# Order of the key and query transfers, place of one copy and of filler matmuls in a kernel of three attentions and two convolutions

## The chip, the cores and the metric

One Trainium2 chip, 8 cores. The batch has 8 images and each core computes one of them from its own copy of the weights; the cores exchange nothing. The metric is the device time in microseconds of the slowest core. Engines are named TensorE (PE in rows), VectorE (DVE), ScalarE (ACT), GpSimd (POOL) and SyncE (SP); SPq is the DMA queue that SyncE fills.

## The reference

An image has 64 channels and 64 x 64 pixels, so N = 4096 positions. Four layers follow each other:

```
layer 0   xq = x fake-quantised to 8 bits
          q, k, v = 32-channel projections of xq (weights fake-quantised)
          z = softmax(q^T k) v^T, fake-quantised
          x = fake-quantised(xq + projection of z to 64 channels)
layer 1   q, k (32 channels), v (64 channels) = projections of x
          similarity = exp(-|q_n - k_m|^2 / (2 sigma^2))
          x = x + softmax(similarity) v^T, read back as (64, 64, 64) without a transpose
layer 2   two 3x3 convolutions of the signs of x with the signs of the weights,
          each with biases, PReLU and a residual
layer 3   f, g (8 channels), h (64 channels) = projections of x
          x = gamma * h softmax(f^T g) + x
```

The result must agree in float32 over 4096 x 4096 attention matrices, which are never stored whole.

## The kernel before

**Tiles and stages.** The positions are 4 blocks of 1024 queries (`BLOCKS`), a block two halves of 512. Keys go in 32 chunks of 128 (`CHUNKS`). One step of an attention is one chunk of keys against one block of queries: TensorE writes the scores into PSUM (`score`, L1079), ScalarE takes the exponential (L917; in layer 1 two exponentials, L912 and L892), TensorE multiplies with the values (`weigh`, L1132, in layer 0 `weigh_quarters`, L1108) into `ps_o`. The sums of the exponentials are split over GpSimd (L708), queues with accumulating DMAs (L726, L728), VectorE (L1548) and TensorE (L1145).

**The order of the work** is a list of slots worked out before the program is built. One slot is one step of an attention; START says in which slot each attention begins, and every engine runs through the same slots, doing for each what it has there: the step, the maxima of `MAXIMA[slot]`, the tasks of `TASKS`. TensorE does a task in its slot, ScalarE and GpSimd one slot later, VectorE two slots later. Inside a slot VectorE puts the slot's maxima on a list, does the tasks, then works off the list. `into(bank)` on TensorE waits until the last reader of a PSUM bank is done.

**Layer 0's start.** GpSimd quantises the image, block by block; TensorE projects queries and keys of a block (`project`, L951), ScalarE rounds them to float16 (`first_parts`, L797, tile `high`), VectorE writes what the rounding left off (`second_parts`, L1376, tile `low`). Queries and keys stand in `q` and `k` as three parts stacked over the partitions, so each of the 12 pieces of a block goes by its own DMA of 32 KB on SyncE's queue (L597 for `high`, L600 for `low`), block after block, high pieces ahead of low ones. Block 0 is placed by ScalarE and VectorE. `high` and `low` have two buffers each, so a block's rounding waits until the block two before is placed. One semaphore `placed` a block counts the 12 pieces.

**Wide maxima.** The first block of queries needs its row maxima ahead of the attention: 4 groups (one for each block of keys) of 8 (`wide_maximum`, L1204 to L1208). Each takes a pair of banks, in turn (0, 1), (2, 3) and (5, 6), the latter being `ps_m`. TensorE writes the difference of two score tiles into the second bank (two matmuls) and one tile into the first (one matmul); ScalarE applies Relu to the difference (`find_excess`, L868); VectorE adds and reduces (L1291). The groups stand in slots 4 to 7 and the value projections of blocks 1 to 3 (`transposed_values`, L980) in slots 5, 6 and 7, behind the maxima of their slot, in the banks 6, 5, 6. After the last maximum VectorE reduces once more (L1414), GpSimd splits the result in two float16 parts (L685 to L669), and TensorE turns them into rows (`as_rows`, L988). Ahead of these rows in layer 0 stand eight filler matmuls (`warm`, L944), which write a tile that nobody reads. Layer 3 has the same piece with two matmuls a maximum (L1200, L1208), without fillers.

**The end of an attention block.** `take_weighted` copies `ps_o` to `unnorm` (L617; on ScalarE in layers 0 and 3, on VectorE in layer 1), `invert` takes reciprocals of the sums (VectorE, L1508), `spread_inverses` spreads them over partitions (TensorE, L1176), `divide` multiplies (VectorE, L1518) and, in layer 1, writes the transposed `tab` (L1527), from which `mix_channels` (L999) starts layer 2. In the last block of layers 1 and 3 the denominators are closed ahead of the last two weighings. In layer 1's last block `spread_inverses` begins with eight fillers.

Of the kernel before, what the change touches and what calls it, by code (L numbers as in the profile page):

```python
# [26 lines left out]
F16 = mybir.dt.float16  # L27
# [7 lines left out]
D = 32  # L35
P = 128
HALF = 512
# [117 lines left out]
START = {0: 12}  # L155
# [55 lines left out]
def lay_out_start():  # L211
# [6 lines left out]
    lay_out_wide_maxima(0, (4, 5, 6, 7))  # L218
# [123 lines left out]
def program(nc, a_x, a_wall, a_fq, a_conv, a_convn, a_vec, a_cst, out):  # L342
    ctx = ExitStack()
    with ctx:
# [154 lines left out]
        placed = {L: [sem(f"placed_{L}_{j}") for j in range(BLOCKS)] for L in (0, 1)}  # L499
# [40 lines left out]
        def high_places(L, j):  # L540

            n = block_number(L, j) % 2
            return [(dst[row:row + D, pixels(j, t)], high[64 * t + D * i:64 * t + D * (i + 1), n, :])
                    for t in range(2) for i, dst, row in ((0, q[L], 0), (0, q[L], D), (1, k[L], 0), (1, k[L], 2 * D))]

        def low_places(L, j):

            n = block_number(L, j) % 2
            return [(dst[row:row + D, pixels(j, t)], low[64 * t + D * i:64 * t + D * (i + 1), n, :])
                    for t in range(2) for i, dst, row in ((0, q[L], 2 * D), (1, k[L], D))]  # L550
# [29 lines left out]
        def _(sp):  # L580
# [204 lines left out]
        def _(act):  # L785
# [3 lines left out]
            def first_parts(L, j, at):  # L789

                n = block_number(L, j)
                if n > 1:

                    before = block_before(L, j, 2)
                    act.wait_ge(placed[before[0]][before[1]], PLACED)
                act.wait_ge(proj_ready[L], j + 1)
                act.activation(high[:, n % 2, :], landing(at), ACT.Identity, bias=v(V_BQK[L])).then_inc(high_ready[L], 1)  # L797
                if (L, j) in PLACED_BY_ENGINES:
                    act.wait_ge(high_ready[L], j + 1)
                    for dst, src in high_places(L, j)[1::2]:  # L800
                        act_copy(dst, src).then_inc(placed[L][j], 16)
# [888 lines left out]
```

## Time and profile before

| what | value |
|---|---|
| runs of the kernel before | 819.09, 819.76, 877.15 us; median 819.76 |
| profiled execution | 818.13 us; span of its slowest core 816.2 us |
| spans of the eight cores | 813.0 to 816.2 us |
| TensorE, ScalarE, GpSimd, VectorE busy | 93%, 73%, 75%, 62% of the span |
| first attention | about 60 to 280 us |
| second attention | about 280 to 526 us |
| convolutions | about 530 to 559 us |
| third attention, its projections and maxima ahead of it | about 560 to 816 us |

Times in rows are microseconds from the start of the span on core 4, the slowest. A row of a timeline has the start, the length, the engine, the line of the kernel, the operation, the tiles written and read with their shapes, and how many instructions were merged into the row; behind it, in brackets, the idle time ahead of it and what ended it. Matmuls overlap: the length of one is longer than the distance to the next. PEclk is the clock granted to TensorE as a share of 2.4 GHz; 0.50 is 1.2 GHz.

### The profile page before, as it was taken

Reading aid. Unit: us, or ns where it says so; the run is one execution under the profiler, and the core shown is the slowest. Engines: PE = TensorE matmul, PEld = TensorE weight load, DVE = VectorE, ACT = ScalarE, POOL = GpSimd, SP = SyncE. Lnnn points to the kernel's source line nnn. Section 1 sums busy time; section 2 is a strip of 40 time slices with the busy share of each in tenths; the row PEclk is TensorE's granted clock in tenths of the full one; section 3 lists DMA queues with packets and bytes.
Section 4 is the critical chain, followed back from the end, with each engine's and each line's share of the span. In section 5 each row is a group of like instructions: output and inputs, shape, how many; then the busy total and the mean of one; then the engine's idle time right before and its main releaser. Section 6 shows DMA issues by size and latency. Waiting matters only on the chain.

```text
span 816.2 us, 13133 instructions; the slowest of 8 cores (813.0 to 816.2 us)
## 1 busy us (share of the span) xinstructions
PE 758.0 (93%) x4931; PEld 223.1 (27%) x4931; DVE 504.7 (62%) x742; ACT 596.8 (73%) x849; POOL 610.2 (75%) x420
## 2 busy tenths in 40 slices
PE   5889999999989889999999999988899989989997
PEld 2243333333333313221122221253232222222222
DVE  7779878877736665059340030188969879788362
ACT  1566665675687699999999999546857657657683
POOL 8708889779769776879889899642069788788595
PEclk9999999999999999999999999999979999999999
DMA  5104835836810000000000000000008638358242
GB/s 140 38 23 107 163 76 129 173 73 133 166 32 8 14 1 21 1 1 0 1 1 1 0 1 1 1 1 1 1 26 167 117 101 157 67 135 161 53 84 46
DMA packets 17632, 49.46 MB, mean 61 GB/s; under 512 B 3104, under 2 KB 5792, under 8 KB 17568
## 3 DMA queue, kind: packets, MB, share of 16 engines
q0 software_dynamic: 11520, 41.95, 24.9%
q1 hardware_dynamic: 6048, 6.67, 3.0%
q8 instruction: 39, 0.64, 0.3%
q14 instruction: 25, 0.20, 0.1%
HBM read 2.86 MB, written 1.05 MB: 5 GB/s over the span
## 4 chain that ended last, share of the span: by engine, by line
PE 58%; issue 12%; DVE 11%; ACT 9%; POOL 8%; DMA 1%; SPq 0%; ACTq 0%; DVEq 0%; POOLq 0%
PE ps_o L1132 20%; PE ps_s L1079 11%; PE ps_o L1108 9%; PE ps_m L1225 6%; POOL sum_p L708 6%; ACT probs L892 4%; PE ps_s L1225 3%; PE ps_d L1145 3%; ACT sim L912 2%; DVE sim L1291 2%; ACT probs L917 1%; DVE padded L557 1%; DVE maxes L1296 1%; PE ps_d L980 1%; PE ps_d L1176 1%
## 5 line engine op out<-in xcount | busy, mean ns | idle before, releaser
L708 POOL TENSOR_TENSOR sum_p<-sum_p,probs 128x1024 f32<-128x1024 f32 x171 | 428.3, 2505 | 36.8 <-ACT probs L917 17.7
L917 ACT ACTIVATE probs<-ps_s 128x512 f32<-128x512 f32 x512 | 276.9, 596 | 134.5 <-PE ps_s L1079 127.3
L1132 PE MATMUL ps_o<-probs,values 128*64 128x512 f32 x1024 | 279.1, 624 | 13.9 <-ACT probs L892 9.6
L1296 DVE TENSOR_REDUCE maxes<-ps_m 128x1 f32<-128x512 f32 x252 | 167.4, 685 | 30.9 <-PE ps_m L1225 27.5
L1079 PE MATMUL ps_s<-q,k 128*128 128x512 f16 x512 | 155.5, 384 | 4.5 <-ACT probs L917 2.9
L912 ACT ACTIVATE sim<-ps_s 128x1024 f32<-128x1024 f32 x128 | 130.1, 1094 | 7.3 <-PE ps_s L1079 7.2
L892 ACT ACTIVATE probs<-sim 128x2048 f32<-128x2048 f32 x64 | 126.8, 1982 | 2.0 <-POOL sum_p L708 1.9
L1296 DVE TENSOR_REDUCE maxes<-ps_s 128x1 f32<-128x512 f32 x132 | 90.7, 687 | 24.9 <-PE ps_s L1225 15.9
L1225 PE MATMUL ps_m<-k,q 96*128 96x512 f16 (+1 forms) x252 | 86.9, 394 | 3.3 <-DVE maxes L1296 2.8
L1108 PE MATMUL ps_o<-probs,values 128*32 128x256 f32 x1024 | 82.3, 393 | 0.3 <-ACT unnorm L787 0.3
L617 DVE COPY unnorm<-ps_o 128x512 f32<-128x512 f32 x4 | 2.8, 692 | 127.6 <-PE ps_d L1145 83.5
L1132 PEld LDWEIGHTS ps_o<-probs,values 128*64 128x64 f32 x1024 | 51.4, 135 | 101.2 <-issue 56.7
L728 POOL DMA_DIRECT2D sum_v<-probs x67 | 64.6, 972 | 16.1 <-ACT probs L917 12.9
L1079 PEld LDWEIGHTS ps_s<-q,k 128*128 128x128 f16 x512 | 36.9, 97 | 119.6 <-issue 44.0
L1548 DVE TENSOR_TENSOR sum_v<-sum_v,probs 128x1024 f32<-128x1024 f32 x26 | 51.1, 1964 | 24.5 <-ACT probs L917 15.8
L708 POOL TENSOR_TENSOR sum_p<-probs 128x1024 f32<-128x1024 f32 x12 | 29.3, 2445 | 49.3 <-ACT probs L917 34.2
L1079 PE MATMUL ps_s<-k,q 32*128 32x512 f16 x256 | 52.0, 395 | 1.2 <-ACT probs L917 1.2
L1225 PE MATMUL ps_s<-k,q 96*128 96x512 f16 (+1 forms) x132 | 51.6, 391 | 0.8 <-DVE maxes L1296 0.6
L1225 PEld LDWEIGHTS ps_m<-k,q 96*128 96x128 f16 (+1 forms) x252 | 20.9, 94 | 75.5 <-DVE maxes L1296 66.3
L685 POOL TENSOR_SCALAR own<-own 128x8 f32<-128x8 f32 x8 | 3.7, 466 | 48.2 <-DVE own L1414 48.2
L1108 PEld LDWEIGHTS ps_o<-probs,values 128*32 128x32 f32 x1024 | 20.3, 108 | 52.4 <-issue 38.7
L1291 DVE CUSTOM_DVE_ANT_0 sim<-ps_s,sim 128x512 f32<-128x512 f32 x44 | 29.0, 688 | 8.9 <-ACT sim L868 8.3
(222 smaller groups left out, 732.0 us busy)
## 6 DMA issues: line engine op xcount, KB each, us to landing
sum_v<-probs POOLq DMA_DIRECT2D x80, 512.0 KB, 4.6
xin<-in_x SPq DMA_DIRECT2D x4, 256.0 KB, 7.6
out<-x SPq DMA_DIRECT2D x4, 256.0 KB, 3.4
q<-high SPq DMA_DIRECT2D x28, 32.0 KB, 1.9
k<-high SPq DMA_DIRECT2D x28, 32.0 KB, 1.9
x<-in_convn SPq DMA_DIRECT2D x1, 576.0 KB, 8.6
q<-low SPq DMA_DIRECT2D x14, 32.0 KB, 2.1
k<-low SPq DMA_DIRECT2D x14, 32.0 KB, 2.4
```

The costliest lines, as they stand in the source:

```text
L708: tt(total[:, :], other, probs_of(L, g), ALU.add).then_inc(pool_sum[L], 1)
L728: pool.dma_start(total, probs_of(L, g), accum_op=ALU.add).then_inc(queue_sum[L][chain], 16)
L892: act.activation(probs[:, to:to + 2, :], sim[:, at:at + 2, :], ACT.Exp).then_inc(probs_ready[1], 1)
L912: act.activation(sim[:, g % 4, :], s_tile(g), ACT.Exp).then_inc(sim_ready, 1)
L917: act.activation(probs_of(L, g)[:, bank(t)], landing(score_bank(L, g, t)), ACT.Exp)\
L1079: mm = pe.matmul(ps_s[:, at, :], keys, queries, start=True, stop=True)
L1108: mm = pe.matmul(ps_o[D * a:D * (a + 1), col:col + width], left, right[:, a * width:(a + 1) * width], start=(c == 0 and n == 0), stop=(las ...
L1132: mm = pe.matmul(ps_o[half(t), :], values[L][:, c, :], probs_of(L, g)[:, bank(t)], start=(c == 0), stop=(c == CHUNKS - 1))
L1225: pe.matmul(landing(at), left, right, start=True, stop=True).then_inc(max_ready[L], 1)
L1291: dve.tensor_tensor_reduce(excess(i), landing(pair_banks(i)[0]), excess(i), 1.0, LEAST, ALU.add, ALU.max, maxes[:, at:at + 1]).then_inc(ma ...
L1296: dve.tensor_reduce(maxes[:, at:at + 1], landing(max_bank(L, i)), AX.X, ALU.max).then_inc(max_taken[L], 1)
L1548: tt(total, other, probs_of(L, g), ALU.add).then_inc(vector_sum[L], 1)
```

## The change

It has four pieces. The first attention starts one slot later and its wide maxima stand in slots 5 to 8 (the tasks stay where they are). The 12 transfers of a block in layer 0 become two sets of six, all keys of blocks 1 to 3 ahead of all queries, with a semaphore for each set; who needs only keys waits only for keys. The rounded parts of layer 0's last block go into the space of `x1`, which is not in use then, so that its rounding waits for nothing; block 2 still waits for block 0. In the second attention the copy of the last block's `ps_o` is on ScalarE, and the eight fillers ahead of the spreading go. The eight fillers ahead of the rows of maxima stand in layer 3 too.

```diff
-START = {0: 12}
+START = {0: 13}
...
-    lay_out_wide_maxima(0, (4, 5, 6, 7))
+    lay_out_wide_maxima(0, (5, 6, 7, 8))
...
+        keys_placed = [sem(f"keys_placed_{j}") for j in range(BLOCKS)]
+        queries_placed = [sem(f"queries_placed_{j}") for j in range(BLOCKS)]
...
+        def high_of(L, j):
+            if L == 0 and j == BLOCKS - 1:
+                return x1[:, bank(j)].bitcast(F16)[:, 0:HALF]
+            return high[:, block_number(L, j) % 2, :]
+        def low_of(L, j):
+            if L == 0 and j == BLOCKS - 1:
+                return x1[:, bank(j)].bitcast(F16)[:, HALF:BLOCK]
+            return low[:, block_number(L, j) % 2, :]
...
+        def wait_for_buffer(eng, L, j):
+            if L == 0:
+                if j == 2:
+                    eng.wait_ge(keys_placed[0], PLACED)
+                return
+            if j >= 2:
+                eng.wait_ge(placed[j - 2], PLACED)
+            else:
+                eng.wait_ge(keys_placed[2 - j], PLACED // 2)
+                eng.wait_ge(queries_placed[2 - j], PLACED // 2)
...
-            for L in (0, 1):
-                for j in range(BLOCKS):
-                    if (L, j) in PLACED_BY_ENGINES:
-                        continue
-                    sp.wait_ge(high_ready[L], j + 1)
-                    for dst, src in high_places(L, j):
-                        sp.dma_start(dst, src).then_inc(placed[L][j], 16)
-                    sp.wait_ge(low_ready[L], j + 1)
-                    for dst, src in low_places(L, j):
-                        sp.dma_start(dst, src).then_inc(placed[L][j], 16)
+            for kind, landed in ((1, keys_placed), (0, queries_placed)):
+                for j in range(1, BLOCKS):
+                    sp.wait_ge(high_ready[0], j + 1)
+                    for dst, src in high_places(0, j, (kind,)):
+                        sp.dma_start(dst, src).then_inc(landed[j], 16)
+                    sp.wait_ge(low_ready[0], j + 1)
+                    for dst, src in low_places(0, j, (kind,)):
+                        sp.dma_start(dst, src).then_inc(landed[j], 16)
...
-                for L in (0, 3):
+                for L in (0, 3) if slot < START[1] + (BLOCKS - 1) * CHUNKS + WEIGH_LAG[1] else LAYERS:
                     take_weighted(act, act_copy, slot, L)
...
+            def wait_for_keys(L, j):
+                if L == 1:
+                    pe.wait_ge(placed[j], PLACED)
+                else:
+                    pe.wait_ge(keys_placed[j], PLACED // 2 if j else PLACED)
...
+                if L == 0 and j and c == 0:
+                    pe.wait_ge(queries_placed[j], PLACED // 2)
...
             def spread_inverses(L, j):
-                if L == 1 and j == BLOCKS - 1:
-                    warm(8, 2)
                 into(SPARE)
...
+                if L == 0 and i == 0:
+                    pe.wait_ge(queries_placed[j], PLACED // 2)
...
-                    if L == 0 and j == 0:
+                    if j == 0:
                         warm(8, SUMS)
...
-                take_weighted(dve, dve.tensor_copy, slot, 1)
+                if slot < START[1] + (BLOCKS - 1) * CHUNKS + WEIGH_LAG[1]:
+                    take_weighted(dve, dve.tensor_copy, slot, 1)
```

Layer 1's transfers keep their order and the semaphores `placed`.

## Rows read from the trace of the kernel before

**Rows 1.** The page, chain that ended last: share of the span by engine.

```profile
PE 58%; issue 12%; DVE 11%; ACT 9%; POOL 8%; DMA 1%; SPq 0%; ACTq 0%; DVEq 0%; POOLq 0%
```

**Rows 2.** Windows of core 4: us, busy (x) by engine, PEclk, DMA share, GB/s.

```profile
520.00:560.00 40.00, 34.39 (x324) 18.04 (x324) 28.21 (x40) 16.32 (x18) 13.22 (x13) 1.00 0.01 1
...
592.00:602.00 10.00, 8.43 (x34) 3.09 (x35) 6.25 (x10) 3.15 (x6) 5.04 (x5) 0.50 0.00 0
```

**Rows 3.** Timeline, TensorE, start: start us, us, line, tiles, count [idle before].

```profile
29.14 0.39 PE L1204 MATMUL ps_s<-k,q 128*128 128x512 f16 x1
...
49.95 1.10 PE L980 MATMUL ps_m<-wall,xq 128*128 128x64 f32 x8 [1.31 <-DVE maxes L1291]
...
50.89 0.38 PE L1204 MATMUL ps_s<-k,q 128*128 128x512 f16 x1
...
55.42 0.38 PE L1204 MATMUL ps_s<-k,q 128*128 128x512 f16 x1
...
58.74 0.41 PE L988 MATMUL ps_d<-ident,own_parts 128*32 128x128 f16 x8
```

**Rows 4.** Timeline, ScalarE, the same stretch.

```profile
31.24 0.69 ACT L797 ACTIVATE high<-ps_o,vec 128x512 f16<-128x512 f32 x1 [5.13 <-DMA k<-low]
...
51.09 0.38 ACT L787 ACTIVATE values<-ps_m 128x256 f32<-128x256 f32 x1 [2.04 <-PE ps_m L980]
...
51.52 1.25 ACT L868 ACTIVATE sim<-ps_s 128x512 f32<-128x512 f32 x2
```

**Rows 5.** Timeline, VectorE, the same stretch.

```profile
52.26 0.69 DVE L1291 CUSTOM_DVE_ANT_0 sim<-ps_s,sim 128x512 f32<-128x512 f32 x1 [2.37 <-ACT sim L868]
...
56.79 0.69 DVE L1291 CUSTOM_DVE_ANT_0 sim<-ps_s,sim 128x512 f32<-128x512 f32 x1
```

**Rows 6.** Timeline, SyncE's DMA queue, the same stretch.

```profile
29.38 0.59 SPq L600 DMA_DIRECT2D k<-low  x1
```

**Rows 7.** Timeline, TensorE, end of the second attention.

```profile
524.03 1.94 PE L1132 MATMUL ps_o<-probs,values 128*64 128x512 f32 x8
```

**Rows 8.** Timeline, VectorE, end of the second attention.

```profile
526.12 0.69 DVE L617 COPY unnorm<-ps_o 128x512 f32<-128x512 f32 x1 [44.07 <-PE ps_o L1132]
...
526.72 1.75 DVE L1508 RECIPROCAL inverses<-ps_d 128x256 f32<-128x256 f32 x1
...
529.73 0.69 DVE L1518 TENSOR_TENSOR zt<-unnorm,ps_d 128x512 f32<-128x512 f32 x1 [1.26 <-PE ps_d L1176]
```

**Rows 9.** Timeline, ScalarE, behind the second attention.

```profile
536.00 1.05 ACT L787 ACTIVATE padded<-padded 64x1024 bf16<-64x1024 bf16 x1 [13.57 <-DVE padded L557]
```

**Rows 10.** Timeline, TensorE, end of the third attention.

```profile
809.16 1.94 PE L1132 MATMUL ps_o<-probs,values 128*64 128x512 f32 x8
```

**Rows 11.** Timeline, VectorE, end of the third attention.

```profile
812.31 0.69 DVE L1518 TENSOR_TENSOR zt<-unnorm,ps_d 128x512 f32<-128x512 f32 x1 [1.26 <-PE ps_d L1176]
```

**Rows 12.** Timeline, TensorE, convolutions and start of the third attention.

```profile
552.99 1.51 PE L1013 MATMUL ps_s<-padded,conv_w 128*64 128x512 bf16 x12 [1.28 <-ACT padded L787]
...
592.91 0.62 PE L988 MATMUL ps_m<-ident,own_parts 128*32 128x128 f16 x8 [2.65 <-POOL own_parts L669]
...
598.09 1.97 PE L1132 MATMUL ps_o<-probs,values 128*64 128x512 f32 x4
...
600.53 1.98 PE L980 MATMUL ps_d<-wall,x 128*128 128x128 f32 x8
...
602.44 0.39 PE L1079 MATMUL ps_s<-k,q 32*128 32x512 f16 x2
```

**Rows 13.** Windows of cores 4 and 5, columns as in rows 2.

```profile
core 4: us, PE busy (x) PEld busy (x) DVE busy (x) ACT busy (x) POOL busy (x), PEclk, DMA share, GB/s
724.00:728.00 4.00, 3.60 (x14) 0.88 (x16) 2.88 (x6) 1.32 (x3) 3.01 (x2) 0.64 0.95 213
...
core 5: us, PE busy (x) PEld busy (x) DVE busy (x) ACT busy (x) POOL busy (x), PEclk, DMA share, GB/s
724.00:728.00 4.00, 4.00 (x28) 0.90 (x24) 3.89 (x7) 2.66 (x6) 3.12 (x3) 1.00 0.99 207
```

More of the change, by code:

```diff
@@ L498, in program @@
         tile_ready = sem("tile_ready")
-        placed = {L: [sem(f"placed_{L}_{j}") for j in range(BLOCKS)] for L in (0, 1)}
+        placed = [sem(f"placed_1_{j}") for j in range(BLOCKS)]
+        keys_placed = [sem(f"keys_placed_{j}") for j in range(BLOCKS)]
+        queries_placed = [sem(f"queries_placed_{j}") for j in range(BLOCKS)]
         v_ready = sems("v_ready")
@@ L538, in program, with high_places, low_places @@
         xm_ready = sem("xm_ready")
[L540 to L550, printed above, removed]
+        def high_of(L, j):
[6 more added lines that the diff above has]
+            return low[:, block_number(L, j) % 2, :]
+        def high_places(L, j, kinds=(0, 1)):
+            return [((q, k)[i][L][row:row + D, pixels(j, t)], high_of(L, j)[64 * t + D * i:64 * t + D * (i + 1), :])
+                    for t in range(2) for i in kinds for row in ((0, D), (0, 2 * D))[i]]
+        def low_places(L, j, kinds=(0, 1)):
+            return [((q, k)[i][L][row:row + D, pixels(j, t)], low_of(L, j)[64 * t + D * i:64 * t + D * (i + 1), :])
+                    for t in range(2) for i, row in ((0, 2 * D), (1, D)) if i in kinds]
+        def wait_for_buffer(eng, L, j):
[8 more added lines that the diff above has]
+                eng.wait_ge(queries_placed[2 - j], PLACED // 2)
         def half_of_signs(eng, i, j, t):
@@ L589, in _ @@
             sp.dma_start(conv_whole, a_convn).then_inc(conv_loaded, 16)
-            for L in (0, 1):
-                for j in range(BLOCKS):
-                    if (L, j) in PLACED_BY_ENGINES:
-                        continue
-                    sp.wait_ge(high_ready[L], j + 1)
-                    for dst, src in high_places(L, j):
-                        sp.dma_start(dst, src).then_inc(placed[L][j], 16)
-                    sp.wait_ge(low_ready[L], j + 1)
-                    for dst, src in low_places(L, j):
-                        sp.dma_start(dst, src).then_inc(placed[L][j], 16)
+            for kind, landed in ((1, keys_placed), (0, queries_placed)):
[6 more added lines that the diff above has]
+                        sp.dma_start(dst, src).then_inc(landed[j], 16)
+            for j in range(BLOCKS):
+                sp.wait_ge(high_ready[1], j + 1)
+                for dst, src in high_places(1, j):
+                    sp.dma_start(dst, src).then_inc(placed[j], 16)
+                sp.wait_ge(low_ready[1], j + 1)
+                for dst, src in low_places(1, j):
+                    sp.dma_start(dst, src).then_inc(placed[j], 16)
             for j in range(BLOCKS):
@@ L789, in first_parts @@
             def first_parts(L, j, at):
[L791 to L795, printed above, removed]
+                wait_for_buffer(act, L, j)
                 act.wait_ge(proj_ready[L], j + 1)
-                act.activation(high[:, n % 2, :], landing(at), ACT.Identity, bias=v(V_BQK[L])).then_inc(high_ready[L], 1)
+                act.activation(high_of(L, j), landing(at), ACT.Identity, bias=v(V_BQK[L])).then_inc(high_ready[L], 1)
                 if (L, j) in PLACED_BY_ENGINES:
@@ L800, in first_parts @@
                     for dst, src in high_places(L, j)[1::2]:
-                        act_copy(dst, src).then_inc(placed[L][j], 16)
+                        act_copy(dst, src).then_inc(keys_placed[j], 16)
             def round_tiles(j, at):
@@ L1065, in score @@
                     else:
-                        pe.wait_ge(placed[L][c // QCHUNKS], PLACED)
+                        wait_for_keys(L, c // QCHUNKS)
                     if L == 1 and c:
@@ L1193, in wide_maximum @@
                     else:
-                        pe.wait_ge(placed[L][keys], PLACED)
+                        wait_for_keys(0, keys)
                 if i == 0:
```

14 lines of the change are left out of this document (6 added, 8 removed).

## The prediction

> **What bounds the kernel now.** I read the page first. Its chain by engine gives TensorE 58% of the span and no other engine more than 11% [rows 1]: a change pays only where TensorE waits, or where its clock is low. So I then asked for the busy time by stage and looked for stretches where TensorE is idle or its granted clock is under 1.00, and read the timelines of the engines there. The change touches three such places.
>
> First, the start of the first attention. Thirty-two wide maxima (three matmuls on TensorE, one Relu on ScalarE, one reduction on VectorE each) run from 29.14 to about 57.5 us. They are a pipeline with one pace: seven of them take TensorE from 50.89 to 55.42, so 0.647 us each and 0.216 a matmul [rows 3]. The least time would be 32 x 0.647 = 20.7 plus the three value projections laid between them, 0.94 each (49.95 to 50.89), so about 23.5 us; it takes 26.9 to the end of the last one (55.42 + 0.65 - 29.14). About 3.4 us are stalls. One begins on ScalarE: the rounding of the last block's projection, whose matmuls stand right ahead of the first maximum on TensorE and so end by 29.2 [rows 3], starts only at 31.24, released by a DMA of the second block's keys [rows 4]: with two buffers it must wait for the block two before.
>
> Second, the end of the second attention: the last two weighings start at 524.03 and end at 525.97; then VectorE copies (0.69), takes the reciprocal (1.75), TensorE spreads it, and the division starts at 529.73 [rows 7, 8]. Everything in the convolutions waits for that division.
>
> Third, the start of the third attention: TensorE is idle 2.65 us until 592.91 [rows 12], and its granted clock over the ten us from 592 is 0.50, the lower level, 1.2 GHz [rows 2].
>
> I sum against the profiled execution: 816.2 us span, 818.13 device time, 1.6 under the median of the three runs shown, 819.76. The differences are then set on that median.
>
> **Part 1, keys first and a buffer of its own for the last block.** No arithmetic is added or removed. START 12 to 13 and the maxima's slots 5 to 8 move the maxima one slot behind everything else: on VectorE the low parts of blocks 2 and 3 now come ahead of the maxima, and on TensorE each value projection comes one group of eight maxima earlier. The 36 DMAs of this layer are the same, in another order: 18 for keys, then 18 for queries. One issue takes SyncE 0.59 us [rows 6]. Block 1's last key still goes out near 29, block 3's behind 12 more issues, near 37, landing near 39; the maxima that read block 3's keys run after 49. The 18 queries follow until 37 + 18 x 0.6 = 48, about where the queue ends now; their first reader runs behind 58. So the queue is hidden, with about 10 us to spare; without that cover TensorE would wait at those maxima one for one.
>
> The new times of the pipeline, with the hand-overs of now: TensorE's start of a maximum to ScalarE's 0.63 (50.89 to 51.52), to VectorE's 1.37 (50.89 to 52.26), VectorE 0.69 [rows 3 to 5].
> - ScalarE rounds block 3 at 29.25 in place of 31.24, VectorE's low part follows (30.0 to 30.7), and its first maximum starts near 30.7. TensorE need not wait at the fourth (its first bank is free near 31.4, wanted at 31.5). Maxima 0 to 7: 29.14 to 34.3.
> - The first value projection now stands here: 1.1 us to its last result, 0.38 for ScalarE's copy [rows 3, 4]. The ninth maximum uses the bank that it fills (ps_m's second), so TensorE waits for that copy: next start 34.3 + 1.1 + 0.4 + 0.1 = 35.9. That is 0.65 worse than now, a new wait.
> - Maxima 8 to 15 to 41.1. The second projection needs ps_m's first bank, freed by maximum 14, which starts at 35.9 + 6 x 0.647 = 39.8: 39.8 + 1.37 + 0.69 + 0.1 = 41.95. Then 0.94: 42.9. Now it waits for the very last of its group, with everything drained.
> - Maxima 16 to 23 start at 42.9 and the last at 47.4; the third projection's bank is free with ScalarE's Relu of it, 47.4 + 0.63 + 0.60 + 0.1 = 48.75, and 0.94 more is 49.7.
> - Maxima 24 to 31: the last starts at 49.7 + 7 x 0.647 = 54.2, against 55.42.
>
> So 1.2 us come off, not the 2 of the stall on ScalarE: two projections still stop TensorE, and the third, laid behind the last maximum now, comes on the path. The rows of the maxima, 58.74, come at 57.5; the eight fillers ahead of them (8 x 0.216 = 1.7) end at 56.6, still in time. Bounds: a loss of 0.65, if the new wait comes and no stall goes; a gain of 3.4, if no stop is left (last maximum at 29.14 + 31 x 0.647 + 3 x 0.94 = 52.0). I take 1.2, near the middle, because the banks name the stops one by one. The waits that are added (TensorE on keys and queries, the second layer's first roundings on both) find their semaphores long reached; behind SyncE's queue stand the second layer's transfers, which are 200 us away.
>
> **Part 2, the copy on ScalarE.** ScalarE has nothing for 13.57 us until 536.0 [rows 9]. VectorE's reciprocal needs only the denominators, whose matmuls end as the last weighings begin, so it runs beside them, and the copy beside the spreading. Eight fillers (1.7 us) go; they lay beside the reciprocal, and TensorE no longer idles there. The third attention already ends this way: with the copy on ScalarE and no fillers there, and from its two weighings at 809.16 to the division at 812.31 are 3.15 us [rows 10, 11]. Here the same piece takes 529.73 - 524.03 = 5.70 [rows 7, 8]. The gain is 2.55 us; behind it the tab writes, the mixing and all that follows simply move, and the eight fillers ahead of the mixing stay. Bounds: 1.75, if only the reciprocal left the path and ScalarE's copy took as long as VectorE's did, and 2.55, since the spreading can't begin before the weighings end.
>
> **Part 3, eight fillers at the third's rows.** They start when the last wide maximum ends (592.91 - 2.65 = 590.3), last 1.7 and end near 592.0; the rows wait for GpSimd until 592.9 [rows 12]. So they delay nothing at the upper clock, and the idle time before the rows falls from 2.65 to 0.9. In the convolutions gaps of 1.28 [rows 12] leave the granted clock at 1.00 over 40 us [rows 2]. If it holds here too, the piece from 592.91 to the fourth score at 602.44 goes at 2.4 GHz: rows 0.62 to the 0.41 of the first layer (0.2) [rows 3, 12]; the first score's hand-over 0.2; two maxima before the first weighing 0.3; that weighing 1.97 to half of 1.94 (0.9, by issue) [rows 7, 12]; the maximum behind it 0.2; the value projection 1.98 to about 1.1 (0.9). Sum 2.7 us. VectorE's maxima and ScalarE's exponentials, at their own pace, keep the rest. Afterwards TensorE sets the pace at the upper clock as now, so 2.7 stays to the end. Bounds: a loss of 0.9, if the clock is down before the fillers (8 x 0.43 = 3.5, until 593.8); a gain of 4.2, half of the 8.43 us that TensorE is busy in the ten at the lower clock [rows 2]. I take 2.7, the sum of the pieces.
>
> Here a page can be set beside the trace. On cores 4 and 5 the same piece of the program, 724 to 728, ran at 0.64 and 1.00 [rows 13]: the same waits don't always bring the clock down. The Trainium skill (TensorE: Matmul & The Clock Gate, Part 1: The HAM clock gate) says that the monitor behind this clock runs free of the program and that the point of change differs between runs for that reason; the trace agrees, by these two cores. By that rule the fillers make a fall less likely and can't exclude it: with the fall, 816.0; without, 813.3.
>
> **Sum.** 1.2 + 2.55 + 2.7 = 6.45; 818.13 - 6.45 = 811.7 in the profiled execution's terms, and 819.76 - 6.45 = 813.3 on the median.
>
> **Rivals.**
> - The clock falls at the third's start all the same (0.22). For it: sparse matmuls between 593 and 597, waiting for VectorE and ScalarE, and cores that differ [rows 13]. Against: 0.9 idle is under the 1.28 that left it alone. It gives 819.76 - 1.2 - 2.55 = 816.0.
> - The projections' stops eat part 1 (0.09): they hang on which bank is free when, and one more stop of 1 us undoes the gain. It gives 819.76 - 5.25 = 814.5.
> - Another low stretch goes (0.05): a stretch such as core 4's at 724 costs 4 x (1 - 0.64) = 1.4 us [rows 13], and all work moves in time; one gone gives 811.9.
> - Slower (0.04): without the eight fillers at the second attention's end, TensorE's clock falls to 1.2 GHz for the convolutions. At the third's start ten us at that clock cost 2.7; the 30 us from 530 to 560 would cost 8.1: 819.76 - 6.45 + 8.1 = 821.4. It decides from an idle time of TensorE behind 526 beyond the 1.28 seen harmless; I reckon with 0.5 there.
>
> **How the numbers follow.** The forecast has 0.6, with a range of its own of 811.8 to 814.8. The rest is as above. A range of 809.8 to 818.0 takes in the clock's fall, part 1 at nothing on top of it (817.2), and one low stretch less; outside stay the slower case and all three parts at their lower ends at once (819.76 + 0.65 - 1.75 + 0.9 = 819.6). Two per cent, about what a measurement of this kernel tells from no change, is 16 us, over twice the sum: within it 0.96, faster and slower beyond it 0.02 each.
>
> **What would show it.** Right: ScalarE rounds block 3 near 29.3; the last wide maximum starts on TensorE near 54.2 and the rows near 57.5; the second attention's division 3.15 us behind its last weighings' start; the granted clock 1.00 through the third's start, its fourth score some 6.8 us behind its rows (9.5 now). Wrong: TensorE waiting at a maximum for a DMA of keys, a granted clock of 0.50 behind the new fillers, or in the convolutions.

## The result and the profile after

The changed kernel takes 815.7 us (median of 5 runs, 814.96 at the lowest) against 819.34 for the kernel before, measured beside it. The ratio is 0.9944 with a 95% interval of 0.9928 to 0.9961: faster by about half a per cent, within 2% of no change. One run of each kernel lay over 860 us; it is among the five of the median and in no ratio.

Lines of the kernel moved by 20 to 35; its slowest core in the profiled execution is now core 1 (813.8 us), while the rows of before are core 4's, so distances are compared and not times of day.

**The start.** TensorE's timeline:

```profile
29.45 0.39 PE L1235 MATMUL ps_s<-k,q 128*128 128x512 f16 x1
...
34.64 1.00 PE L1004 MATMUL ps_m<-wall,xq 128*128 128x64 f32 x8
36.12 0.39 PE L1235 MATMUL ps_m<-k,q 128*128 128x512 f16 x1 [0.48 <-ACT values L815]
...
42.14 1.10 PE L1004 MATMUL ps_m<-wall,xq 128*128 128x64 f32 x8 [0.67 <-DVE maxes L1324]
...
48.89 1.10 PE L1004 MATMUL ps_m<-wall,xq 128*128 128x64 f32 x8 [0.47 <-ACT sim L892]
...
54.37 0.38 PE L1235 MATMUL ps_s<-k,q 128*128 128x512 f16 x1
...
57.67 0.41 PE L1012 MATMUL ps_d<-ident,own_parts 128*32 128x128 f16 x8 [0.77 <-POOL own_parts L697]
```

From the first wide maximum to the rows of the maxima it is 57.67 - 29.45 = 28.22 us, 29.60 before [rows 3]. The three stops are there as idle times with their causes: 0.48 ahead of the ninth maximum, for ScalarE's copy of the projected values; 0.67 ahead of the second projection, for VectorE's maximum; 0.47 ahead of the third, for ScalarE's Relu. ScalarE's timeline shows what made room for them:

```profile
29.55 0.69 ACT L821 ACTIVATE x<-ps_o,vec 128x512 f16<-128x512 f32 x1 [3.14 <-PE ps_o L975]
```

The last block is rounded 0.1 us behind the first wide maximum's start, where it was 2.1 behind [rows 3, 4], and it waits for its matmuls and no longer for a DMA.

**The end of the second attention**, on TensorE, VectorE and ScalarE:

```profile
522.27 1.94 PE L1165 MATMUL ps_o<-probs,values 128*64 128x512 f32 x8
524.28 1.08 PE L1207 MATMUL ps_d<-inverses,cst 128*64 128x256 f32 x8
```

```profile
522.47 1.76 DVE L1539 RECIPROCAL inverses<-ps_d 128x256 f32<-128x256 f32 x1 [42.15 <-issue]
525.48 0.69 DVE L1549 TENSOR_TENSOR zt<-unnorm,ps_d 128x512 f32<-128x512 f32 x1 [1.26 <-PE ps_d L1207]
```

```profile
524.32 0.60 ACT L815 ACTIVATE unnorm<-ps_o 128x512 f32<-128x512 f32 x1 [3.59 <-PE ps_o L1165]
```

The reciprocal stands beside the weighings, ScalarE's copy beside the spreading. From the weighings' start to the division: 525.48 - 522.27 = 3.21 us; before it was 5.70 [rows 7, 8], and 3.15 in the third attention [rows 10, 11].

**The third attention's start**, TensorE's timeline and windows (columns as in rows 2):

```profile
586.25 1.89 PE L968 MATMUL ps_o<-filler 128*128 128x512 f16 x8 [0.27 <-ACT sim L892]
588.54 0.41 PE L1012 MATMUL ps_m<-ident,own_parts 128*32 128x128 f16 x8 [0.40 <-POOL own_parts L697]
...
593.34 1.98 PE L1165 MATMUL ps_o<-probs,values 128*64 128x512 f32 x4
...
595.78 2.08 PE L1004 MATMUL ps_d<-wall,x 128*128 128x128 f32 x8
597.79 0.61 PE L1112 MATMUL ps_s<-k,q 32*128 32x512 f16 x2
```

```profile
586.00:591.00 5.00, 3.60 (x23) 1.35 (x23) 3.49 (x11) 0.71 (x2) 0.65 (x3) 1.00 0.00 0
591.00:601.00 10.00, 9.83 (x33) 3.32 (x35) 5.05 (x9) 4.27 (x10) 5.96 (x3) 0.50 0.00 0
```

The eight fillers stand ahead of the rows and the idle time there is 0.40, not 2.65 [rows 12]. The rows run at the upper clock. But from 591 to 601 the granted clock is 0.50 all the same: the weighing takes 1.98 and the projection 2.08 (1.97 and 1.98 before [rows 12]), and the fourth score comes 597.79 - 588.54 = 9.25 us behind the rows, 9.53 before.

The page's chain by engine has moved too:

```profile
PE 54%; issue 16%; POOL 13%; DVE 8%; ACT 7%; DMA 1%; SPq 0%; ACTq 0%; POOLq 0%; DVEq 0%
```

GpSimd holds 13% of the chain, 8% before [rows 1], and TensorE 54%.

**All cores.** One core's span hangs on where its clock happened to fall. The table therefore gives distances between landmarks of the profiled executions, each a mean over the eight cores, worked out from timelines such as those above. "Start" runs from the first wide maximum to the first score; "division" from the end of the second attention's last weighing to its division; "fourth score" from the third attention's rows to its fourth score; "first block" from there to ScalarE's copy of the first block's output; "second" and "third" are the blocks behind it, copy to copy. The last column is the timed ratio with its interval, or the time in us where a kernel ran once.

| kernel | start | division | fourth score | first block | second | third | ratio |
|---|---|---|---|---|---|---|---|
| before | 31.30 | 3.75 | 9.45 | 49.97 | 55.01 | 53.79 | 1 |
| changed | 29.94 | 1.27 | 8.99 | 50.98 | 54.65 | 54.28 | 0.9944 [0.9928, 0.9961] |
| third part alone | 31.17 | 3.75 | 9.24 | 51.03 | 54.45 | 53.95 | 1.0012 [0.9998, 1.0026] |
| second part alone | 31.31 | 1.27 | 9.32 | 49.39 | 55.39 | 54.17 | 0.9942 [0.9921, 0.9962] |
| first part alone | 29.95 | 3.75 | 9.56 | 49.59 | 55.38 | 54.12 | 0.9983 [0.9966, 1.0000] |
| changed, third part undone | 29.94 | 1.26 | 9.34 | 49.38 | 55.37 | 54.15 | 0.9934 [0.9912, 0.9956] |
| changed, seven fillers more | 29.95 | 1.27 | 7.38 | 49.66 | 54.26 | 54.26 | 0.9923 [0.9897, 0.9950] |
| changed, only those seven | 30.15 | 1.27 | 10.69 | 50.37 | 54.24 | 54.45 | 817.41, one run |
| changed, twelve fillers ahead | 29.95 | 1.26 | 8.69 | 50.84 | 54.66 | 53.84 | 816.3, one run |
| slots alone | 31.80 | 3.75 | 9.55 | 50.22 | 54.63 | 54.12 | 820.5, one run |
| changed, transfers block by block | 29.95 | 1.27 | 8.90 | 50.75 | 54.82 | 54.00 | 814.95, one run |
| changed, projections in free banks | 27.63 | 1.27 | 9.03 | 51.25 | 54.45 | 54.10 | 0.9916 [0.9889, 0.9942] |
| banks and seven fillers | 27.63 | 1.27 | 7.37 | 49.94 | 54.66 | 54.23 | 0.9890 [0.9869, 0.9910] |
| the same and fillers in two waits | 27.62 | 1.27 | 7.37 | 49.91 | 53.87 | 53.11 | 0.9851 [0.9827, 0.9876] |

So the change gives 1.36 us at the start, 2.48 at the division and 0.46 at the fourth score, and loses 1.01 in the block behind it: 3.29 together. The two blocks behind that change by -0.36 and +0.49, and the medians of the two kernels differ by 3.6.

### The profile page after: what moved, and what is told of

It reads as the page before. It is cut to its first block, busy times and chain, and to the rows that moved or that the text cites. A ratio compares the mean times of both kernels' runs of the same rounds, so it can differ in the third digit from the quotient of the medians.

```text
span 813.8 us, 13136 instructions; the slowest of 8 cores (809.5 to 813.8 us)
## 1 busy us (share of the span) xinstructions
PE 758.6 (93%) x4931; PEld 223.3 (27%) x4931; DVE 503.5 (62%) x741; ACT 598.0 (73%) x850; POOL 609.5 (75%) x420
## 4 chain that ended last, share of the span: by engine, by line
PE 54%; issue 16%; POOL 13%; DVE 8%; ACT 7%; DMA 1%; SPq 0%; ACTq 0%; POOLq 0%; DVEq 0%
PE ps_o L1165 18%; PE ps_s L1112 10%; PE ps_o L1141 8%; POOL sum_p L736 7%; PE ps_m L1258 6%; PE ps_s L1258 3%; PE ps_d L1178 3%; ACT probs L916 3%; DVE sim L1324 2%; ACT sim L936 2%; ACT probs L941 1%; DVE padded L581 1%; DVE maxes L1329 1%; PE ps_d L1004 1%; POOL sum_v L756 1%
## 5 line engine op out<-in xcount | busy, mean ns | idle before, releaser
L1539 DVE RECIPROCAL inverses<-ps_d 128x256 f32<-128x256 f32 x8 | 14.0, 1754 | 62.5 <-issue 42.1
```

## The experiments

### Each part alone

The third part alone, in the kernel before:

```diff
-                    if L == 0 and j == 0:
+                    if j == 0:
                         warm(8, SUMS)
```

> The kernel before with part 3 alone: eight fillers ahead of the third attention's rows. Theory A (the thin work of the third's first steps, where TensorE waits for VectorE and ScalarE, brings the clock down whatever stands ahead of the rows): the granted clock still falls to 0.50 within some 6 us behind the rows on all or nearly all cores, the fourth score comes about 9 us behind the rows (9.4 in the kernel before, mean of the cores), and the time is within 1 us of the kernel before (ratio 0.999 to 1.001). Theory B (the prediction's: the idle 2.65 us ahead of the rows brings it down, so the fillers cure it when they stand alone): clock 1.00, fourth score 6.8 us behind the rows, time 2.7 us less (ratio 0.9967).

Measured: on every core the clock falls, 2.7 to 4.4 us behind the rows; the fourth score comes at 9.24, and the ratio is 1.0012. Theory A holds for the clock and the score; it allowed a ratio up to 1.001, which lies inside the interval of 0.9998 to 1.0026. The prediction's reason, theory B, falls: 2.7 us aren't there. The first block becomes 1.06 us longer (49.97 to 51.03), which eats the 0.21 at the fourth score. The mean of its "start" is pulled by two cores (29.51 and 31.88; the others 31.31 to 31.34), though the edit touches nothing there. On the core with 31.88 the granted clock is 0.50 from 29.7 us on, just as its maxima run.

The second part alone:

```diff
-                for L in (0, 3):
+                for L in (0, 3) if slot < START[1] + (BLOCKS - 1) * CHUNKS + WEIGH_LAG[1] else LAYERS:
                     take_weighted(act, act_copy, slot, L)
...
-                if L == 1 and j == BLOCKS - 1:
-                    warm(8, 2)
...
-                take_weighted(dve, dve.tensor_copy, slot, 1)
+                if slot < START[1] + (BLOCKS - 1) * CHUNKS + WEIGH_LAG[1]:
+                    take_weighted(dve, dve.tensor_copy, slot, 1)
```

> The kernel before with part 2 alone: the second attention's last copy on ScalarE, its eight fillers gone. Theory A: division 1.27 us behind the end of the last weighing (3.76 before), 2.5 us less in all (ratio 0.997). Rival: the lower clock or a GpSimd backlog in the third attention takes the 2.5 us back, so that the division comes early and the time stays within 0.5 us.

Measured: the division at 1.27 us on every core, as expected, and a ratio of 0.9942, as low as that of the whole change. The time fell by more than the 2.5 us of the part (an interval of 0.9921 to 0.9962 is 3.1 to 6.5 us); the excess has no place in the landmarks, which give 2.48 there, 0.13 up to the fourth score and 0.58 in the first block, and take back 0.38 in each of the two blocks behind. Most of it is a matter of which core is slowest. Over the runs that count, the mean of the eight spans fell from 815.29 to 812.06 us, by 3.2, and the span of the slowest core, which is what is timed, from 818.13 to 813.14, by 5.0.

The first part alone, which is the changed kernel with the two others undone:

```diff
+                if L == 1 and j == BLOCKS - 1:
+                    warm(8, 2)
...
-                    if j == 0:
+                    if L == 0 and j == 0:
...
-                if slot < START[1] + (BLOCKS - 1) * CHUNKS + WEIGH_LAG[1]:
-                    take_weighted(dve, dve.tensor_copy, slot, 1)
+                take_weighted(dve, dve.tensor_copy, slot, 1)
```

> The kernel before with part 1 alone: keys ahead of queries, own buffer for the last block, maxima one slot later. Theory A: from the first wide maximum on TensorE to the first score 29.94 us on every core (31.32 before), 1.4 us less in all (ratio 0.9983). Rival: the gain at the start is lost where TensorE waits for other engines in the first attention, so that the first weighed block's copy comes no earlier; then 0.

Measured: 29.95 on every core (29.94 to 29.96) and a ratio of 0.9983, both as theory A said.

### What the third part does to the clock

Seven fillers more, behind the rows, where TensorE waits for VectorE's maxima and ScalarE's exponentials:

```diff
                 for of in MAXIMA[slot][:1]:
                     maximum(*of)
+                if slot == START[3] - 1:
+                    warm(3, SUMS)
...
                 for of in MAXIMA[slot][1:]:
                     maximum(*of)
+                if slot in (START[3], START[3] + 1):
+                    warm(2, SUMS)
```

> The changed kernel with seven fillers more among the third attention's first steps: three behind the first maximum ahead of the first score, two each behind the first and second step's maxima, in the output bank that the first weighing clears. Theory A (thin work brings the clock down): the granted clock stays 1.00 at the third's start, the fourth score comes about 6.8 us behind the rows (9.0 in the changed kernel, mean of the cores), and the time is 2 to 4 us under the changed kernel, 811.5 to 813.5, less what GpSimd, near its own limit ahead of the block's end, takes back (0.6 us). Rival C (the clock falls for another reason, as the 32-row matmuls or the float32 ones): fall as before and 0.5 to 1 us more time for the fillers.

Measured: 813.22 us, ratio 0.9923. TensorE's timeline on its slowest core, and the 20 us from 586 and the 2.60 us from the rows on in both kernels, each on its slowest core:

```profile
590.15 0.41 PE L1012 MATMUL ps_m<-ident,own_parts 128*32 128x128 f16 x8 [0.40 <-POOL own_parts L697]
...
590.81 0.82 PE L968 MATMUL ps_o<-filler 128*128 128x512 f16 x3
...
592.34 0.61 PE L968 MATMUL ps_o<-filler 128*128 128x512 f16 x2
...
594.25 0.60 PE L968 MATMUL ps_o<-filler 128*128 128x512 f16 x2
...
595.11 1.08 PE L1165 MATMUL ps_o<-probs,values 128*64 128x512 f32 x4
...
597.53 0.39 PE L1112 MATMUL ps_s<-k,q 32*128 32x512 f16 x2
```

```profile
core 7: us, PE busy (x) PEld busy (x) DVE busy (x) ACT busy (x) POOL busy (x), PEclk, DMA share, GB/s
586.00:606.00 20.00, 19.05 (x106) 6.33 (x106) 15.38 (x31) 11.25 (x22) 11.78 (x9) 1.00 0.03 13
...
590.10:592.70 2.60, 2.55 (x19) 0.92 (x19) 1.99 (x4) 0.57 (x2) 0.00 (x0) 1.00 0.00 0
```

```profile
core 1: us, PE busy (x) PEld busy (x) DVE busy (x) ACT busy (x) POOL busy (x), PEclk, DMA share, GB/s
586.00:606.00 20.00, 18.43 (x82) 6.39 (x82) 12.37 (x24) 7.84 (x16) 10.63 (x8) 0.74 0.02 7
...
588.50:591.10 2.60, 1.72 (x15) 0.64 (x15) 2.02 (x4) 0.59 (x2) 0.00 (x0) 1.00 0.00 0
```

Granted clock 1.00 against 0.74 (0.74 to 0.83 on the eight cores of the changed kernel, 1.00 on all eight here). In the 2.60 us from the rows on TensorE is busy 2.55 with these fillers and 1.72 in the changed kernel, where the clock falls at their end. The weighing takes 1.08 and not 1.98, the fourth score comes at 7.38 on every core, and the first block is back at 49.66. Theory A holds, rival C falls. The forecast of 6.8 was short by 0.6; the seven fillers take about 1.5 us (7 x 0.216), and not all of it fits into the waits.

The changed kernel without its eight fillers ahead of the rows:

```diff
-                    if j == 0:
+                    if L == 0 and j == 0:
                         warm(8, SUMS)
```

> The changed kernel with part 3 undone (no fillers ahead of the third attention's rows), parts 1 and 2 kept. Theory A (the fillers only move the low stretch later in the program, where it lies on float32 weighings): fourth score about 9.4 us behind the rows, the first block's copy 49.4 us behind that score (50.98 in the changed kernel), and the time 0.5 to 1.5 us under the changed kernel, 814.2 to 815.2. Rival: the fillers are worth what the fourth score gained, 0.45 us, and the time is that much more, 816.2.

Measured: 814.49 us, fourth score 9.34, first block 49.38. By landmarks theory A holds: the fillers gain 0.35 at the score and lose 1.60 in the first block. In the second block they gain 0.72, since only four of the eight cores have a low stretch (a time at a granted clock of 0.50) there and all eight have one without the fillers; the third adds 0.13 of loss, so 0.66 is lost over the three blocks. By ratio, 0.9934 against 0.9944 with overlapping intervals, the two kernels aren't told apart. The mean of the eight spans says more: in the four runs of this kernel it is 810.8 to 811.2 us, in the four of the changed kernel 811.6 to 813.1. The two sets were measured apart, so the difference of about 1.1 us is a sign and no proof.

The other way round, only the seven later fillers:

```diff
-                    if j == 0:
+                    if L == 0 and j == 0:
                         warm(8, SUMS)
...
+                if slot == START[3] - 1:
+                    warm(3, SUMS)
...
+                if slot in (START[3], START[3] + 1):
+                    warm(2, SUMS)
```

> The changed kernel with the seven later fillers among the third's first steps and without the eight ahead of the rows. Theory A in its narrow form (only the thin work behind the rows matters): clock 1.00 on all cores, fourth score 7.4 us behind the rows as with both. In its wide form (the idle 2.65 us ahead of the rows and the thin work behind them are one stretch, and both have to be filled): the clock falls within 2 us of the rows on most cores, as in the kernel before, and the fourth score comes about 9.5 us behind the rows or later.

```profile
590.53 0.41 PE L1012 MATMUL ps_m<-ident,own_parts 128*32 128x128 f16 x8 [2.65 <-POOL own_parts L697]
...
591.19 0.82 PE L968 MATMUL ps_o<-filler 128*128 128x512 f16 x3
...
596.35 1.98 PE L1165 MATMUL ps_o<-probs,values 128*64 128x512 f32 x4
```

On core 6, its slowest, TensorE is idle 2.65 us ahead of the rows, and the first weighing takes 1.98. The clock falls on all cores, 0.9 us ahead of the rows to 2.1 behind them, and the fourth score comes at 10.69, where the same kernel without any filler there has it at 9.34: fillers at the lower clock only stand in the way. The wide form holds: idle time and thin work are one stretch, and each half must be filled for the other to help.

Twelve fillers ahead of the rows, none behind:

```diff
-                        warm(8, SUMS)
+                        warm(12 if L else 8, SUMS)
```

> The changed kernel with twelve fillers in place of eight ahead of the third attention's rows, so that TensorE is busy until GpSimd's parts are there (0.4 us idle in the changed kernel). Theory A (the thin work behind the rows decides): the clock falls as in the changed kernel, 2 to 5.5 us behind the rows, for 6.8 or 10.2 us, fourth score about 9 us behind the rows. Rival: the 0.4 us left idle is what brings it down; then 1.00 and 6.8 to 7.4 us.

Here the cores part (windows of two of them, 586 to 606):

```profile
core 4: us, PE busy (x) PEld busy (x) DVE busy (x) ACT busy (x) POOL busy (x), PEclk, DMA share, GB/s
586.00:606.00 20.00, 18.61 (x112) 6.19 (x111) 15.32 (x25) 11.54 (x23) 14.92 (x11) 1.00 0.11 45
...
core 5: us, PE busy (x) PEld busy (x) DVE busy (x) ACT busy (x) POOL busy (x), PEclk, DMA share, GB/s
586.00:606.00 20.00, 18.82 (x87) 6.36 (x85) 11.37 (x20) 7.73 (x15) 10.68 (x8) 0.74 0.04 16
```

TensorE's idle time ahead of the rows is gone on all eight cores (0.40 in the changed kernel). Core 4 keeps the clock and has its fourth score at 7.00; the other seven lose it, with 8.36 to 9.25. So the thin work alone, with no idle time ahead of the rows, brings the clock down on most cores but not on each: theory A holds, with one core of eight against it.

### What the first part is made of

The slots alone, in the kernel before:

```diff
-START = {0: 12}
+START = {0: 13}
...
-    lay_out_wide_maxima(0, (4, 5, 6, 7))
+    lay_out_wide_maxima(0, (5, 6, 7, 8))
```

> The kernel before with START 13 and the wide maxima in slots 5 to 8 alone: transfers and buffers as before. Theory (the buffer of its own is what makes part 1): ScalarE still rounds the last block only when block 1 is placed, near 31.2, and VectorE's low part of it now stands ahead of the first maximum, which starts at 32.6 or later; from the first wide maximum to the first score 30.9 to 31.9 us, no gain over the kernel before (31.32). Rival (the order of the maxima and projections is what makes it): 29.9 to 30.3.

```profile
31.48 0.69 ACT L797 ACTIVATE high<-ps_o,vec 128x512 f16<-128x512 f32 x1 [5.12 <-DMA k<-low]
```

On core 5, its slowest, ScalarE's rounding of the last block waits for the DMA of block 1's keys as before, and the start takes 31.80 us on the mean of the cores, half a microsecond more than before. The slots gain nothing without the buffer.

The transfers in their old order, in the changed kernel:

```diff
-            for kind, landed in ((1, keys_placed), (0, queries_placed)):
-                for j in range(1, BLOCKS):
-                    sp.wait_ge(high_ready[0], j + 1)
+            both = ((0, queries_placed), (1, keys_placed))
+            for j in range(1, BLOCKS):
+                sp.wait_ge(high_ready[0], j + 1)
+                for kind, landed in both:
                     for dst, src in high_places(0, j, (kind,)):
                         sp.dma_start(dst, src).then_inc(landed[j], 16)
-                    sp.wait_ge(low_ready[0], j + 1)
+                sp.wait_ge(low_ready[0], j + 1)
+                for kind, landed in both:
                     for dst, src in low_places(0, j, (kind,)):
                         sp.dma_start(dst, src).then_inc(landed[j], 16)
```

> The changed kernel with the transfers in the order of before, block by block, queries and keys together; slots, buffer and separate semaphores kept. Theory (the order of the transfers is hidden): block 3's last key piece goes out near 45 and lands near 47, the maxima that read it start near 49.8, so the first score still comes 29.94 us behind the first wide maximum. Rival (keys first is what makes part 1): TensorE waits at the maxima of blocks 2 or 3 for a DMA, 30.5 or more.

```profile
43.85 1.20 SPq L623 DMA_DIRECT2D k<-x  x2
```

The last key pieces leave SyncE's queue from 43.85 on core 3 and land 1.9 us behind their issue, the maxima that read them start at 49.40, and the start takes 29.95. "Keys first" is worth nothing here: the buffer is what makes part 1, in slots that put VectorE's low parts first. The buffer in the slots of before wasn't run, so what it gives by itself is open.

The value projections in banks that no maximum uses:

```diff
-        lay(at, "v", 0, j, None, MAX_BANK + j % 2)
+        lay(at, "v", 0, j, None, (MAX_BANK, SPARE, SUMS, SPARE)[j])
```

> The changed kernel with the value projections of blocks 1 to 3 in ps_d, ps_o and ps_d in place of ps_m's banks. Theory A (the prediction's for part 1: each projection's stop hangs on its bank, 0.48, 0.67 and 0.47 us of idle TensorE in the changed kernel): the idle times ahead of the projections and of the ninth maximum go, the first score comes 27.9 to 28.4 us behind the first wide maximum (29.94), 1.6 to 2.0 us less in all. Rival: the pace of ScalarE and VectorE, about 0.65 us a maximum as TensorE's own, takes it back, as the value copies stand between the Relus on ScalarE: 0.5 us or less.

```profile
28.29 0.39 PE L1235 MATMUL ps_s<-k,q 128*128 128x512 f16 x1
...
33.48 1.00 PE L1004 MATMUL ps_d<-wall,xq 128*128 128x64 f32 x8
34.32 0.38 PE L1235 MATMUL ps_m<-k,q 128*128 128x512 f16 x1
...
54.20 0.41 PE L1012 MATMUL ps_d<-ident,own_parts 128*32 128x128 f16 x8 [0.78 <-POOL own_parts L697]
```

On core 6 the ninth maximum (34.32) follows the first projection (33.48) without an idle time. The start takes 27.63 on every core, 2.31 under the changed kernel; the forecast was 1.6 to 2.0, and the rival's 0.5 falls. The three stops show 1.62 us of idle time on TensorE and cost 2.31. That the pipeline drains at a stop and has to fill again would explain the rest; no run separates it. With keys needed some 2 us earlier the order of the transfers may matter again; that was not tried.

### Both, and one wait more

> The changed kernel with both: value projections in the free banks, and the seven later fillers in the third attention. If the two gains are independent, the time is that of the seven fillers (813.2) less 1.6 to 2.0, so 811 to 812 (ratio to the kernel before 0.990). Rival: GpSimd, near its own limit in the first attention too, or a low stretch of the clock at another place of the slowest core, takes the bank gain back: 813.

Its edit is that of the seven fillers and that of the banks together. Measured: 810.75 us, ratio 0.9890, just below the 811 to 812 that independence asked for; start 27.63, fourth score 7.37. Neither gain takes from the other.

To it, three fillers each in two slots of the second and third block of the third attention, into the bank of the next score:

```diff
+                if slot in [divide_slot(3, j) + n for j in range(BLOCKS - 2) for n in (0, 1)]:
+                    warm(3, score_bank(3, slot + 1 - START[3], 0))
                 for of in MAXIMA[slot][1:]:
                     maximum(*of)
```

> The faster version (free banks, seven later fillers) with three fillers each in two slots of the third attention's second and third block, where TensorE waits 1.4 us for VectorE's division and the clock falls for 3.4 us on many cores (second block 53.9 or 55.4 us long, third 52.9 or 54.3 and more). Theory A (the same mechanism): fillers in that wait keep the clock, blocks of 53.9 and 53.0 on all cores, 1 to 2 us less, 809 to 810. Rival: the fillers find no idle time in one of the two slots and cost 0.65 us a block, or the falls stay; 811 to 812.

```profile
712.02 0.82 PE L968 MATMUL ps_s<-filler 128*128 128x512 f16 x3
...
714.10 0.82 PE L968 MATMUL ps_s<-filler 128*128 128x512 f16 x3
```

```profile
core 5: us, PE busy (x) PEld busy (x) DVE busy (x) ACT busy (x) POOL busy (x), PEclk, DMA share, GB/s
708.00:724.00 16.00, 15.12 (x86) 3.66 (x86) 14.83 (x20) 9.77 (x18) 14.41 (x11) 1.00 0.59 155
```

The clock stays at 1.00 through the wait for VectorE's division; the second block takes 53.87 (53.86 to 53.87) and the third 53.11 on average, 54.66 and 54.23 without these fillers. 807.9 us, ratio 0.9851: below both kernels by intervals that don't touch theirs.

## Why the prediction was right and where it was not

The time, 815.7, lies in the range of 809.8 to 818.0, and not where the forecast had its own range, 811.8 to 814.8. It is close to the first rival's time, 816.0: the clock falls at the third's start all the same. That it came so close is in part luck. The rival put the third part at nothing and the others at 1.2 and 2.55; by landmarks they gave 1.36 and 2.48, and the third took 0.55 away (0.46 at the score, less 1.01 in the block behind). The sums were also set on a median of 819.76, and the result's is 819.34.

**Part 1** held, stop by stop, each within 0.2 us. The forecast gain was 1.2, the measured 1.36. The new wait at the ninth maximum came as the bank said, and so did the stops of the second and third projection. The hidden transfers are shown to be hidden, by the run with the old order.

**Part 2** held: 2.55 forecast, 2.48 measured, with the third attention's end as its model. The slower rival, a clock that falls in the convolutions, did not come: the granted clock is 1.00 on all eight cores from 526 to 580, with an idle time of TensorE of 0.50 ahead of the mixing, the 0.5 that was reckoned with.

**Part 3 failed**, in the sentence that gaps of 1.28 left the clock alone in the convolutions and that 0.9 would do so here. That compared one idle time with another. The convolutions fill the time between their gaps (TensorE is busy 34.39 of 40 us [rows 2]); here the rows are followed by some 5 us in which TensorE does a matmul, waits for VectorE or ScalarE, and does another (busy 1.72 of the 2.60 us ahead of the fall on core 1). The prediction named these sparse matmuls, but only for its first rival, at 0.22. The gap ahead of the rows shrank to 0.4 (less than the forecast 0.9, since the fillers start 0.27 late and take 1.89, not 1.7), and the clock fell a few microseconds later. The seven later fillers show it: they leave every dependence as it was, fill only that thin stretch, and the clock stays on all eight cores. The 2.7 us became 0.46 at the fourth score. Most of the 2.7 were there to be had: with both sets of fillers the piece takes 7.38 and not 9.45, which is 2.07 less.

The term's lower bound, a loss of 0.9, was meant for a clock already down ahead of the fillers; the loss that came has another cause. A fall that comes later lies on other work. In the kernel before, more of the low stretch covers time in which TensorE waits anyway; in the changed one more of it covers weighings in which TensorE is always busy, so the first block takes 1.01 us longer, and 1.60 longer than the kernel without the third part.

The eight cores of a kernel run the same program and differ in where the low stretch lies, so they show what its place costs. In the kernel without the third part it ends ahead of the fourth score on seven cores, whose first block takes 49.14 to 49.15 us; on the eighth it goes on for 4.0 us behind the score, and the block takes 50.97. In the kernel before, four cores with nothing of it behind the score take 49.29 to 49.30, and the four with 1.7 to 4.1 us take 50.07 to 51.13. In the changed kernel two cores have next to nothing of it there (49.71 and 49.77), and six have 1.5 to 4.3 us (50.61 to 52.09).

The two cores with 49.71 and 49.77 are still longer than the 49.29 of before. This second piece of the loss, some 0.45 us, goes with a wait for GpSimd. The split of the next block's maxima stands behind its sums, and TensorE's rows wait for it; GpSimd's timeline and TensorE's on core 1, and TensorE's on core 4 of the kernel before:

```profile
637.45 3.15 POOL L736 TENSOR_TENSOR sum_p<-sum_p,probs 128x1024 f32<-128x1024 f32 x1
639.78 0.97 POOL L713 TENSOR_SCALAR own<-own 128x8 f32<-128x8 f32 x1
```

```profile
641.50 0.41 PE L1012 MATMUL ps_m<-ident,own_parts 128*32 128x128 f16 x8 [1.37 <-POOL own_parts L697]
```

```profile
643.94 0.41 PE L988 MATMUL ps_m<-ident,own_parts 128*32 128x128 f16 x8 [0.82 <-DVE maxes L1296]
```

The idle time ahead of these rows is 0.82 us on all eight cores of the kernel before, and of the one without the third part, and ends with VectorE's maximum. In the changed kernel it is 1.36 to 1.39 on seven cores and ends with GpSimd. On the eighth it is 0.82; that core has 4.3 us of low clock behind the score and takes 51.10 us, where three with 4.0 to 4.3 take 51.55 to 52.09. The wait is part of the 13% that GpSimd has of the chain. So of the block's 1.01, about 0.45 goes with this wait, and the other 0.56 with the place of the low stretch. Why GpSimd comes later there is open.

One reading of the prediction was inexact and did no harm. It set cores 4 and 5 side by side at 724 to 728 [rows 13] as the same piece of the program; core 5 was 1.7 us ahead there. The wait that stands ahead of the low stretch ends at 724.20 on core 4, after 1.40 us; on core 5 it ends at 722.50, after 1.39, and there the clock stays at 1.00 behind it.

The Trainium skill (TensorE: Matmul & The Clock Gate, Part 1: The HAM clock gate) was cited for a monitor that runs free of the program. The runs agree: with the same program the twelve fillers left one core at 1.00 and seven low, the first block of the changed kernel takes between 49.71 and 52.09 on the eight cores, and the clock falls 2.3 to 5.4 us behind the rows. The chance of 0.6 for a clock that holds rested on the gap alone and was too high.

## What to carry to other kernels

In this kernel TensorE's clock was lost to a stretch, not to a gap: look at how thin its work is for some microseconds on both sides of an idle time, and fill all of it or none, since fillers that only moved the fall cost more, by the landmarks, than they gained. Ask also what a low stretch will lie on: on a wait it cost little, on weighings that keep TensorE busy it made the block longer. Read a new wait from the bank or buffer that comes free last; that worked to within 0.2 us here and pointed to a further 2.3 us. A program timed by the slowest of eight cores is judged better by distances between landmarks on all cores than by its time alone, where the effects are under half a per cent.

## What the runs showed that was not expected

Fillers at the lower clock are harmful: seven of them behind an idle time of 2.65 us put the fourth score from 9.34 to 10.69. And a wait of TensorE of 1.4 us for VectorE, which divides and works on the block's output ahead of the maxima, once in a block, went with a lower clock on part of the cores. The second block shows what that costs: over the fourteen kernels of the table and their eight cores, the 52 second blocks without a low stretch take 53.85 to 53.88 us, the 59 with one take 55.35 to 55.47, and the one with a longer one 56.97. With six fillers in two slots of this wait none of the eight cores has one there. The third block is less plain: with a low stretch it takes 54.2 us and more, but without one anything from 52.8 to 54.1.
